# Normalising each half on its own, biases moved to TensorE and GpSimd, and later gates for the weight split

**Trace summary.** One profiled execution on the slowest core, in us unless ns is written; L12 is line 12 of the kernel. 1 busy time (PEld: TensorE's weight loads), 2 busy tenths in 40 slices (PEclk: granted clock), 3 DMA queues, 4 the chain that ended last, 5 costly groups with the idle time before them and its releaser, 6 DMA issues. The chain is left out here.

```text
span 323.9 us, 5866 instructions; the slowest of 8 cores (318.3 to 323.9 us)
## 1 busy us (share of the span) xinstructions
PE 287.3 (89%) x1900; PEld 214.7 (66%) x1900; DVE 210.5 (65%) x579; ACT 184.0 (57%) x370; POOL 56.5 (17%) x73
## 2 busy tenths in 40 slices
PE   7687986999999983987999999999999979599994
PEld 2463563999999962544667666676765544589993
DVE  2658884448666647397988787988871247145763
ACT  2137991665554535577567767676768540256651
POOL 0400018544320001017001103000000002734000
PEclk9799575899999998798999999999999977599998
DMA  7991002211000000003000200110000000772000
GB/s 171 317 321 50 35 0 43 40 33 32 19 26 3 0 2 0 0 0 68 2 0 2 65 2 0 36 34 0 3 0 3 2 32 7 37 47 33 3 2 32
DMA packets 4126, 12.16 MB, mean 38 GB/s; under 512 B 1057, under 2 KB 1698, under 8 KB 3842
## 3 DMA queue, kind: packets, MB, share of 16 engines
q1 hardware_dynamic: 2882, 9.30, 9.9%
q0 software_dynamic: 1216, 2.49, 6.7%
HBM read 9.16 MB, written 1.05 MB: 32 GB/s over the span
## 5 line engine op out<-in xcount | busy, mean ns | idle before, releaser
L1203 DVE TENSOR_REDUCE s_row_max<-s_bank 128x1 f32<-128x512 f32 x128 | 80.8, 683 | 15.0 <-PE s_bank L1332 14.9
L1142 ACT ACTIVATE s_prob<-s_bank 128x512 f32<-128x512 f32 x128 | 69.0, 607 | 31.2 <-PE s_bank L1360 30.4
L1360 PE MATMUL s_bank<-s_q_st,k_pad 128*128 128x256 f32 x256 | 56.1, 309 | 0.8 <-ACT s_whole L1129 0.6
L1360 PEld LDWEIGHTS s_bank<-s_q_st,k_pad 128*128 128x128 f32 x256 | 44.0, 193 | 18.3 <-ACT s_prob L1142 9.3
L1332 PE MATMUL s_bank<-k_pad,s_q_st 128*128 128x512 f32 x128 | 52.7, 426 | 1.8 <-DVE s_row_max L1203 1.5
L605 POOL DMA_INDIRECT f_x_slot<-x_rows,f_x_index x38 | 37.5, 986 | 78.9 <-DVE f_x_index L741 44.0
L851 PE MATMUL f_bank<-w_high,f_x_parts 128*128 x152 | 41.2, 356 | 0.3 <-DVE f_x_parts L777 0.3
L1373 PE MATMUL s_bank<-s_prob,v_all 128*32 128x256 f32 x512 | 34.3, 385 | 0.4 <-ACT s_prob L1142 0.4
L643 ACT ACTIVATE f_turned<-f_bank 128x512 f32<-128x512 f32 (+2 forms) x44 | 23.7, 538 | 19.3 <-PE f_bank L867 18.4
L638 ACT ACTIVATE hid<-f_bank 128x352 f32<-128x352 f32 x38 | 17.6, 463 | 26.9 <-PE f_bank L851 22.9
L876 PE MATMUL f_bank<-w_out,f_turned 128*128 x228 | 32.2, 277 | 0.4 <-DVE both L783 0.3
(11 more groups left out here) (165 smaller groups left out, 387.8 us busy)
## 6 DMA issues: line engine op xcount, KB each, us to landing
w_in<-in_w_in SPq DMA_DIRECT2D x2, 1408.0 KB, 13.5
w_out<-in_w_out SPq DMA_DIRECT2D x2, 768.0 KB
k_pad<-s_k_st SPq DMA_DIRECT2D x12, 128.0 KB, 2.4
pack_b<-in_pack_b SPq DMA_DIRECT2D x1, 777.0 KB
f_x_slot<-x_rows,f_x_index POOLq DMA_INDIRECT x38
x<-in_x SPq DMA_DIRECT2D x2, 256.0 KB, 4.6
x_rows<-both SPq DMA_DIRECT2D x2, 256.0 KB, 3.2
pack_first<-in_pack_first SPq DMA_DIRECT2D x1, 320.0 KB, 3.4
```

Source lines behind the costliest of these rows:

```text
L1142: nc.scalar.activation(prob[n % (2 * GH)][:].rearrange("p a q -> p (a q)"), e_bank(n)[:], ACT.Exp, scale=SCALE).then_inc(exp_done, 1)
L1203: nc.vector.reduce_max(row_max[u % 2][:, t, h, half:half + 1], p_s[n % RING][:], AX_X).then_inc(max_done, 1)
L1360: last = nc.tensor.matmul(e_bank(n)[:, a * UQ:(a + 1) * UQ], k_pad[g % 2][h][:, first:first + P], q_st[g][:, at:at + UQ], start=True, stop ...
```

**Starting point.**

| what | us |
|---|---|
| median of 3 runs | 327.42 (325.13 to 337.79) |
| the profiled execution | 325.66 |
| its span, slowest core (7) | 323.9; the others 318.3 to 322.8 |

**Task.**

```python
x = L0_attn_a_x
x = x + _L0_attn_a_ref(_layernorm(x), w_qkv, b_qkv, w_o, b_o)    # (q k^T) v, no softmax
x = x + _L0_ffn_ref(_layernorm(x), Wg, W1, W2, W3)               # top 2 of 8 experts
x = x + _L0_attn_b_ref(_layernorm(x), Wq, bq, Wk, bk, Wv, bv, Wo, bo)
x = x + _L0_ffn_ref(_layernorm(x), Wg, W1, W2, W3)
```

**Patch.** In the first attention, VectorE takes statistics, inversion and normalisation of the first half (four tiles) ahead of the statistics of the second, whose tiles ScalarE normalises. Transposes wait for single tiles, and those of the second half stand between the fourth and the fifth projection. The output bias is added to x by GpSimd; the part of the bias that comes from the query bias is added by a matmul into the banks of y. The warming matmuls are three in place of five at the start, and read ones in place of `xnt` at the end. ScalarE rounds the second half of `w_in` in the next block. There VectorE splits the rests of experts 4 to 7 in one go behind the routing, and TensorE waits for all the rests at its first expert matmul, no longer ahead of its first transposes.

```diff
-        WARM_FIRST, WARM_LAST = 5, 4
+        WARM_FIRST, WARM_LAST = 3, 4
@@ SyncE
             sp.wait_ge(routing_here, 16)
+            sp.wait_ge(w_here[W_CHUNKS - 1], 16)
             sp.wait_ge(later_in, 16 * 4)
@@ GpSimd
+            pool.wait_ge(fold_here, 16)
+            for u, (lo, hi) in enumerate(HALVES):
+                pool.wait_ge(xn_ready, TILES)
+                nc.gpsimd.tensor_tensor(c.x[:, lo:hi, :], c.x[:, lo:hi, :], bo.unsqueeze(1).broadcast_to([P, CT, D]),
+                                        ALU.add).then_inc(biased, 1)
@@ ScalarE
             for u, (lo, hi) in enumerate(HALVES):
                 norm.root(act, range(lo, hi), u + 1)
-            for u, (lo, hi) in enumerate(HALVES):
+                if u:
+                    act.wait_ge(inverted, 1)
+                    for t in range(lo, hi):
+                        norm.apply_by_scalar(xn[:, t, :], t).then_inc(xn_ready, 1)
                 act.wait_ge(xt_ready, u + 1)
...
-            for n in range(W_CHUNKS):
-                at = w_chunk(n)
-                act.wait_ge(w_here[n], 16)
-                nc.scalar.activation(c.w_high[:, at], c.w_in[:, at], ACT.Copy).then_inc(w_high, 1)
+            act.wait_ge(w_here[0], 16)
+            nc.scalar.activation(c.w_high[:, w_chunk(0)], c.w_in[:, w_chunk(0)], ACT.Copy).then_inc(w_high, 1)
@@ VectorE
-            for u, (lo, hi) in enumerate(HALVES):
-                dve.wait_ge(x_in[u], 16)
-                norm.statistics(own, range(lo, hi))
-            for u, (lo, hi) in enumerate(HALVES):
-                norm.invert(dve, own, range(lo, hi), u + 1)
-                for t in range(lo, hi):
-                    last = norm.apply(xn[:, t, :], t)
-                last.then_inc(xn_ready, 1)
+            dve.wait_ge(x_in[0], 16)
+            norm.statistics(own, range(0, CT))
+            norm.invert(dve, own, range(0, CT), 1)
+            for t in range(CT):
+                norm.apply(xn[:, t, :], t).then_inc(xn_ready, 1)
+            dve.wait_ge(x_in[1], 16)
+            norm.statistics(own, range(CT, TILES))
...
             for n in range(TILES):
+                if n == 1:
+                    norm.invert_for_scalar(dve, own, range(CT, TILES), 2, inverted)
                 dve.wait_ge(kv_ready, n + 1)
...
-            dve.wait_ge(fold_copied, 1)
-            nc.vector.tensor_tensor(bias[:], p_fold[:, 3], bo, ALU.add).then_inc(biased, 1)
-            dve.wait_ge(biased, 1)
             for u, (lo, hi) in enumerate(HALVES):
-                own.did(nc.vector.tensor_tensor(c.x[:, lo:hi, :], c.x[:, lo:hi, :],
-                                                bias[:].unsqueeze(1).broadcast_to([P, CT, D]), ALU.add))
-            for u, (lo, hi) in enumerate(HALVES):
+                dve.wait_ge(biased, u + 1)
                 dve.wait_ge(y_ready, u + 1)
@@ TensorE
+            transposes(0)
             for n in range(TILES):
+                if n == CT:
+                    transposes(1)
+                    vk_of(n - 1)
...
-            nc.tensor.matmul(p_fold[:, 2], wq, vk_wo[:], start=True, stop=True)
-            nc.tensor.matmul(p_fold[:, 3], bq, vk_wo[:], start=True, stop=True).then_inc(fold_ready, 1)
-            pe.wait_ge(fold_copied, 1)
+            nc.tensor.matmul(p_fold[:, 2], wq, vk_wo[:], start=True, stop=True).then_inc(fold_ready, 1)
             for u, (lo, hi) in enumerate(HALVES):
+                nc.tensor.matmul(p_y[u][:], bq, vk_wo[:].unsqueeze(1).broadcast_to([P, CT, D]), start=True, stop=False,
+                                 skip_group_check=True)
+                if u == 0:
+                    pe.wait_ge(fold_copied, 1)
...
-            keep_warm(nc, p_t[0][:], xnt[:, 0:CHUNK], WARM_LAST)
+            keep_warm(nc, p_t[0][:], warm[:], WARM_LAST)
@@ feed_forward
-    W_PARTS = (0, 3, 4, 5, E)
+    W_PARTS = (0, 3, 4, E)
@@ ScalarE
             if first:
-                padded.zero_by_scalar(pads_zeroed)
+                nc.scalar.activation(c.w_high[:, E // 2:], c.w_in[:, E // 2:], ACT.Copy).then_inc(rounded_then_zeroed, 1)
+                padded.zero_by_scalar(rounded_then_zeroed)
@@ VectorE, the last part of the split: 4 experts behind the weight table, was 1 ahead of it and 3 behind
-            if first:
-                split_weights(2)
...
             if first:
-                split_weights(3)
+                split_weights(2)
@@ TensorE
-            if first:
-                pe.wait_ge(w_low, E)
             def load_expert(j):
...
-            load_expert(0)
             for j in STEPS:
                 if 0 <= j < S:
+                    if first and j == 0:
+                        pe.wait_ge(w_low, E)
                     pe.wait_ge(x_low, j + 1)
...
+                if j == -1:
+                    load_expert(0)
```

More of the change, by code:

```diff
@@ L266, in attention_a @@
         fold = s.sb("fold", [P, D])
-        bias = s.sb("bias", [P, D])
         warm = s.sb("warm", [P, CHUNK])
@@ L294, in attention_a @@
         later_in = s.sem("later_in")
+        inverted = s.sem("inverted")
         next_inverted = s.sem("next_inverted")
@@ L387, in _ @@
             nc.vector.tensor_tensor(vk[:], p_fold[:, 0], mask, ALU.mult).then_inc(vk_masked, 1)
-            dve.wait_ge(fold_copied, 1)
-            nc.vector.tensor_tensor(bias[:], p_fold[:, 3], bo, ALU.add).then_inc(biased, 1)
-            dve.wait_ge(biased, 1)
             for u, (lo, hi) in enumerate(HALVES):
-                own.did(nc.vector.tensor_tensor(c.x[:, lo:hi, :], c.x[:, lo:hi, :],
-                                                bias[:].unsqueeze(1).broadcast_to([P, CT, D]), ALU.add))
-            for u, (lo, hi) in enumerate(HALVES):
+                dve.wait_ge(biased, u + 1)
                 dve.wait_ge(y_ready, u + 1)
-                own.wait(own.n)
                 nc.vector.tensor_tensor(c.x[:, lo:hi, :], c.x[:, lo:hi, :], p_y[u][:], ALU.add).then_inc(x_done, 1)
@@ L414, in _, with transposes @@
             pe.wait_ge(first_here, 16)
-            for u, (lo, hi) in enumerate(HALVES):
-                pe.wait_ge(xn_ready, u + 1)
+            def transposes(u):
+                lo, hi = HALVES[u]
                 for t in range(lo, hi):
+                    pe.wait_ge(xn_ready, t + 1)
                     last = nc.tensor.transpose(p_t[u][:, (t - lo) * P:(t - lo + 1) * P], xn[:, t, :], c.ident)
                 last.then_inc(xt_ready, 1)
+            transposes(0)
             for n in range(TILES):
+                if n == CT:
+                    transposes(1)
+                    vk_of(n - 1)
                 pe.wait_ge(xnt_ready, n // CT + 1)
@@ L426, in _ @@
                                  start=True, stop=True).then_inc(kv_ready, 1)
-                if n >= 1:
+                if n >= 1 and n != CT:
                     vk_of(n - 1)
@@ L434, in _ @@
             pe.wait_ge(vkwo_copied, 1)
-            nc.tensor.matmul(p_fold[:, 2], wq, vk_wo[:], start=True, stop=True)
-            nc.tensor.matmul(p_fold[:, 3], bq, vk_wo[:], start=True, stop=True).then_inc(fold_ready, 1)
-            pe.wait_ge(fold_copied, 1)
+            nc.tensor.matmul(p_fold[:, 2], wq, vk_wo[:], start=True, stop=True).then_inc(fold_ready, 1)
             for u, (lo, hi) in enumerate(HALVES):
+                nc.tensor.matmul(p_y[u][:], bq, vk_wo[:].unsqueeze(1).broadcast_to([P, CT, D]), start=True, stop=False,
+                                 skip_group_check=True)
+                if u == 0:
+                    pe.wait_ge(fold_copied, 1)
                 for t in range(lo, hi):
-                    last = nc.tensor.matmul(p_y[u][:, t - lo, :], xnt[:, t * P:(t + 1) * P], fold[:], start=True, stop=True)
+                    last = nc.tensor.matmul(p_y[u][:, t - lo, :], xnt[:, t * P:(t + 1) * P], fold[:], start=False, stop=True,
+                                            skip_group_check=True)
                 last.then_inc(y_ready, 1)
-            keep_warm(nc, p_t[0][:], xnt[:, 0:CHUNK], WARM_LAST)
+            keep_warm(nc, p_t[0][:], warm[:], WARM_LAST)
 def feed_forward(nc, c, padded, tag, T, norm, next_norm=None, out=None):
@@ L555, in feed_forward @@
         if first:
-            pads_zeroed = sem("pads_zeroed")
+            rounded_then_zeroed = sem("rounded_then_zeroed")
             w_low = sem("w_low")
@@ L673, in split_weights @@
             def split_weights(n):
+                if W_PARTS[n] >= E // 2:
+                    dve.wait_ge(rounded_then_zeroed, 1)
                 for e in range(*W_PARTS[n:n + 2]):
```

**Forecast.** The prediction took the kernel as a chain of stages with barriers between them: 3.9 us from the first attention plus 1.4 from the first expert stage, 5.3 in all, with 0.3 allowed for the median, gave 321.8 us, between 317.8 and 325.2.

**After the run.** The edit cost 2.8% of the run time.

The changed kernel takes 335.32 us, the median of four executions (334.52 to 335.88). The ratio to the kernel before, measured at the same time, is 1.0275, with a 95% interval of 1.02 to 1.0351: slower beyond the noise, while it just stays open whether by more than 2%. The kernel before had 325.13, 327.42, 337.79 and 353.77 us in these executions; the last two fell into a slower state, and the ratio leaves them out.

A forecast was written before the change was run, and what follows sets the result against it.

The forecast's parts named there:

- 5.3 us: Whole gain ahead of the first expert loop: 3.9 us from the first attention plus 1.4 us from the first expert stage.
- the later gate: First expert stage: gather, transpose and copy run under the weight splitting; x part at 53.6 in place of 55.0, 1.4 us less.
- The first half normalised ahead of the second: First attention: the first half's transposes and projections run while the second half lands; last key/value addition 3.4 us earlier.
- additions off VectorE: Tail of the first attention: bias addition and both additions to x leave VectorE; with the earlier roots, another 0.9 us or so.
- the roots ahead of the rounding: Tail of the first attention: roots no longer queue behind 2.5 us of rounding; part of the same 0.9 us or so.
- capped by the last load: First attention: of 4.3 us only 3.9 taken, since SyncE waited 3.9 at the barrier after the last load, loads unmoved.
- The key/value additions: First attention on VectorE: first of eight at about 9.2 us in place of 13.96, last near 15.7 in place of 19.05.
- the silent one in the sum: Whole kernel: each microsecond won ahead of the first expert loop is worth a microsecond at the end.
- the one condition that the prediction set: Barrier or first expert loop: early gains count at the end as long as it really opens earlier.
- The way to a slower kernel that the prediction named: TensorE staying at 1.2 GHz through the key/value steps, doubling their 5.1 us; about 330 us; slower by over 2% 0.06.
- The median of before: Starting time of the sum: the median lies a little above the profiled run, allowed for with 0.3 us.

**Why the prediction was wrong.**

**The outcome's main cause.** With the change, TensorE's granted clock falls from 1.0 to 0.81 on all eight cores at 22 us and stays there, apart from stretches at 0.5, until 182 us. The first expert loop then takes 81.9 us in place of 72.5 and the softmax attention 141.4 in place of 136.4, which is 14.3 us more; 5.3 us had been won ahead of the loop. -5.3 + 9.3 + 5.0 - 0.2 = 8.8 us, the difference of the two profiled spans (332.7 and 323.9). Within another execution of the changed kernel, on a chip where the fall came only at 132 us, a core that fell to 0.81 ended at 333.3 us and one that kept 1.0 at 317.7; over all executions there the medians are 333.1 and 319.4, which shows the price of the level by itself.

**That the change draws it** was shown by measuring both kernels in turn: the kernel before took 326.35 us and had no core at 0.81 in 13 of 17 executions, the changed kernel took 334.98 us and had some in all six. This separation is that of one chip: there, none of 12 executions with the new first attention kept 1.0 on every core, and 22 of 29 with the old one did. On the two other chips whose clocks are listed by execution the level was there without the change too: with the old first attention, 7 of 34 executions kept 1.0 on every core on one chip and none of 7 on the other; with the new one none of 14 and none of 10.

**Which part draws it.** The fall that cost the time came at 22 us, inside the first attention; the first matmul of the expert stage, where the new split and the later gate stand, came at 26.4 us. By this order the early fall is the first attention's. Of the later fall, at 131 us, the two halves of the change run singly give a pointer and no more: the new first attention on the old expert stage had 17 of 32 core pairs at 0.81, beside 10 of 44 for the kernel before, and the new split and gate alone had 10 of 32. Within the first attention, two candidates fell. Full clock in the first 12 us is not it: without the three warming matmuls at the start, which leaves the first projections at about half speed until 11 to 13 us, the changed kernel still fell, at 23 to 24 us, and took 336.77 us; and the kernel before with its early gap filled took 325.52 us with 4 of 48 pairs. Ones as the warming operand are not enough: with them the kernel before kept 1.0 on all cores in four of eight executions. What is left, and not told apart, is the run of dense work just ahead of the fall, the bias matmuls of 512 columns with the y matmuls between and the warming on ones behind, or this together with ScalarE's and GpSimd's new work or with the loads, under which that work now lies: from 18 to 24 us TensorE was busy without a gap while the DMA engines were busy 0.9 to 1.0 of the time; before, TensorE was busy 1.09 us of the 2 from 20 to 22, and the DMA engines only 0.26 from 24 to 26. Nor does the dense run suffice by itself: on another chip the same kernel ran it in the same way and kept 1.0 past it. The fall came 0.1 to 1.3 us after the first of the end's warming matmuls on each of the 24 cores that fell between 21 and 25 us. The warming's part in the early fall stays open: with the transposed tiles (`xnt`) in place of ones as its operand, or without it, the kernel fell only at 131 us in its profile, but on the chip of the second the changed kernel itself fell no earlier, and on the chip of the first it was not run.

**Local gains: right.** The first half normalised ahead of the second, additions off VectorE, and the roots ahead of the rounding were to end the first attention 3.9 us earlier, capped by the last load; the copy at the end of the routing behind it came at 45.53 us in place of 49.45, 3.9 earlier. The key/value additions ran from 9.2 to 15.6 us as forecast (9.2 to 15.7), which puts the last of them at 15.6 in place of 19.05, and the wait behind the loads shrank from 3.9 to 0.6 us. The later gate was to give 1.4 us: the first x part was expected to end at 53.6 less 3.9, 49.7 us, and the first two ran from 49.3 to 49.8.

**The step that failed** was the silent one in the sum: that 5.3 us won ahead of the loop arrive unchanged at the end, since everything behind it runs as before. The loop did open earlier, the one condition that the prediction set. The clock of the expert loop was read from the trace of before (1.0) and carried over. The way to a slower kernel that the prediction named was TensorE's clock, and its 330 us was the right side; but it put the loss into the first 25 us at 1.2 GHz, for too little warming. That did not happen: in the key/value steps a projection's pair of matmuls took 0.60 us, where it takes 1.06 with the start left cold, and the granted clock was 1.0 until 22 us. The loss came at 0.81, over the 160 us behind, and with no lack of warming. That the slow case lay on the side of the result was luck. The median of before was allowed for with 0.3 us, which was not what mattered.

**A term that was oversized.** The 5.3 us were read on the core that had the most to gain. On core 7 before, TensorE was granted 0.50 from 12 to 14 us, and three more cores (0, 1 and 5) had such a stretch of some 3 us there; the four without it came to the first expert matmul at 52.6 to 54.0 us, these four at 53.8 to 55.1. Over the eight cores of the two profiles that matmul moves from a median of 53.9 us to 49.6, 4.2 us, and in the measurement where many cores of both kernels kept their clocks, those of the changed kernel ended at a median of 319.4 us and those of before at 322.0, 2.6 us less. Had no core fallen, the gain would have been 2.6 to 4.2 us and not 5.3, an estimate from these medians. Where the slowest core of both kernels was at 0.81, the changed one was 1.2% faster (0.9849 to 0.9906).

**The level itself.** The page "TensorE: Matmul & The Clock Gate" of the Trainium skill, Part 1, under "Seeing it yourself", tells of a peak-current limiter that takes a die to 13/16 of the clock when three or more of its cores run dense matmuls, and holds it there while the load lasts. This case's 0.81 is that ratio, and every fall in its profiles came while all cores ran matmuls. The rest the rows do not bear out. In the profile of the kernel before all eight cores ran the expert loop at 1.0, with TensorE busy 55.92 of 56 us on core 7; where the level came, pairs of cores fell alone; and it did not hold while the load lasted, since at 182 us all cores were back at 1.0 in the middle of the softmax attention's matmuls. The page also says that operands of all ones don't trip it. The kernel before with ones in its warming, 6 of 32 pairs against 9 of 28 beside it, is in line with that, though all its other matmuls had data as before.

**What to carry to other kernels.**

On eight cores, a gain ahead of a TensorE-bound stretch is worth its time only if the clock behind it stays; look at the granted clock of the long stages first in every trace, and compare cores at the same level. A change of the early work on all cores can cost far more at the clock than it saves in waits, here 14 us for 5. Read gains on the median core as well as on the slowest, and time both kernels in turn on more than one chip: the same two kernels came out at 1.03 on one and at 0.99 on another.

**What the runs showed of the hardware.**

- The level of 0.81 lasts about 160 us (22 to 182 us), whether TensorE is dense or not in the meantime: the stretch from 31 to 54 us, mostly the routing, had a mean of 0.55, and the clock came back to 0.81, not to 1.0. With a late fall it was still there 150 us on (134.5 to 287 us on core 1 of the kernel with the split and the gate alone).
- It comes at one of two places in this program, near 22 us or at 130.5 to 135 us, just behind the start of the softmax attention, and costs a core about 14 us at either: 81.9 and 141.4 us in the loop and the softmax attention with the early fall, 73.0 and 150.4 with the late one.
- It takes cores in pairs. In the executions with a list of clocks, cores 0 and 1, 2 and 3, 4 and 5, 6 and 7 were always on the same side.
- There is a costlier form of it. In five executions, with the old and with the new first attention, two to four cores ended at 342 to 352 us with a mean clock of 0.77 to 0.81, where 0.83 to 0.87 was usual for a fallen core. No profile shows how it comes about.
- At 0.81 four warming matmuls took 4.35 us in place of 3.60, and TensorE did 337 matmuls of the loop in 56 us in place of 388, 13% fewer.
